# Feed-forward blocks of a token tower: the down product with the gelu tiles stationary, its bias a row that GpSimd adds to x beforehand

## The chip, the cores and the metric

The kernel runs as one launch on one core of one Trainium2 chip. The metric is the time of that launch on the device, in microseconds; the verdict on a change goes by the median of several runs beside runs of the kernel before on the same chip. The engines are named as in the profile: PE is TensorE (PEld its weight loads), DVE is VectorE, ACT is ScalarE, POOL is GpSimd, SP issues the DMAs from DRAM.

## What is computed

Eight sequences of 512 tokens, each token a row of 128 numbers, go through three parts. The change touches the feed-forward blocks of the first two.

```
# token part, once
x = (emb[ids] + pos) * sqrt(128)
r = layer_norm(x + softmax(k q' / sqrt(128)) v)          # gain and bias
h = layer_norm(r + (gelu(r @ w1 + b1) @ w2 + b2))         # w1 128x512, w2 512x128
# four attention layers on layernorm(h)
for i in range(4):
    x = x + (causal_linear_attention(layer_norm(x)) @ wo[i] + bo[i])
    x = x + (gelu(layer_norm(x) @ w1[i] + b1[i]) @ w2[i] + b2[i])
h = h + x
# experts: 8 experts, two passes scaled by the two top gate shares
h = h + sum over passes and experts of gelu(.. @ W1) @ W2 + biases
```

## The kernel before

All five engines run programs written by hand, with semaphores between them; nothing reorders them. x lies in SBUF with tokens on partitions (128 partitions, 4 tiles of 128 tokens to a sequence). The work goes by pairs of sequences, s = 0 and 1, four pairs to a phase. The phases are: attention of the token part; its feed-forward block; then four times linear attention and a feed-forward block; then the experts.

The feed-forward block of one pair has eight slots, u = 0 to 7, four for each sequence (j is the quarter of the 512 hidden features). In `feed_forward` PE issues for slot u first the up product of two slots later (`ff_up`, three matmuls of 128x512 on halves `x_hi` and `x_lo` of the normalised input, since the up product is split into a high and a low part), and then the down product of slot u: w2's block stationary, the gelu tile `g` (hidden features on partitions, 512 tokens) moving, accumulated over four slots in PSUM bank YB[s]. The result y has features on partitions. So ACT reads it, adds b2 as a bias for each partition and writes `yT` (`ff_bias`), PE transposes `yT` back in four 128x128 pieces (`ff_transposes`, into bank TB[s]), and DVE adds the result to x (`residual` in the layers, `tok_sum` in the token part) and takes the statistics of the next layer norm. POOL makes reciprocal deviations from them (`pool_rstd`).

The input of the next pair takes this way: DVE or ACT normalises x into `n` (`prepare`, `tok_input`), PE transposes it after slots 3 (s = 0) and 6 (s = 1) (`norm_transposes`), ACT applies gain and bias into `hT` (`affine`), DVE splits hT into `x_hi` (a cast) and `x_lo` (a subtraction that waits for the cast) in `split_input`, and PE's up products wait for that split. The first up product of the next pair stands ahead of slot 6.

Two further things matter. In each layer POOL splits a quarter of the experts' weights into high and low halves at the start of the feed-forward phase (`w_up_hi`, `w_up_lo`, `w_dn_hi`, `w_dn_lo`, with a tiny addition into `pool_scratch` between a high and a low one). And in the token part DVE's order for one pair is `tok_sum` of s = 1, two `tok_gain`, `split_input` of s = 0, two statistics, `split_input` of s = 1, two `tok_out`, `tok_sum` of s = 0, where `tok_gain` of s = 1 waits for POOL's `inner_rstd` of s = 1. The order of these two engines there is

```
# POOL, loop over pairs          # DVE
tok_rest(pair - 1)               tok_sum(pair - 1, 1); tok_gain(0); tok_gain(1)
tok_first(pair)                  ...; tok_sum(pair, 0)
```

with `tok_first` the reciprocal deviation of s = 0 and `tok_rest` that of s = 1 and what follows it.

## Time and profile before

| what | value |
|---|---|
| runs of the kernel before | 1168.5, 1170.84, 1171.17 us, median 1170.84 |
| profiled execution | span 1171.4 us, 0.56 above that median |
| PE busy | 1063.1 us (91%) |
| DVE busy | 940.0 us (80%) |
| ACT busy | 724.1 us (62%) |
| POOL busy | 704.3 us (60%) |

Of the profiled execution the span, from the first to the last instruction, is all that is given. Busy shares are means over phases with different limits, so the stretches below count for more than this table.

### The profile page before, as it was taken

What the parts mean: (1) busy time and instruction counts of PE and PEld (TensorE: products, weight loads), DVE (VectorE), ACT (ScalarE), POOL (GpSimd) and SP (SyncE); (2) the same over time, 40 slices, a digit from 0 to 9 for tenths busy, and PEclk for the clock granted to TensorE, in tenths of its full rate; (3) what the DMA queues carried; (4) which work ended last, traced back from release to release, by engine and by line L of the source; (5) the groups of instructions that cost most, each with busy time, mean ns of one, the idle gap of its engine ahead of it and who ended that gap; (6) DMA issues with size and microseconds to landing.
All of it is one profiled execution on the core that took longest, in us unless ns stands there. A gap on an engine that the chain in (4) does not pass through costs nothing.

```text
span 1171.4 us, 19566 instructions
## 1 busy us (share of the span) xinstructions
PE 1063.1 (91%) x5408; PEld 747.9 (64%) x5408; DVE 940.0 (80%) x2428; ACT 724.1 (62%) x1280; POOL 704.3 (60%) x961
## 2 busy tenths in 40 slices
PE   5989888698999899888999898999999999999997
PEld 3766655576667766776667665666666666666664
DVE  2788789788657875678657852999999999999997
ACT  2333545465566555655566554777878778777786
POOL 7632266776237542666147523679777777777755
PEclk9999999799999999999999999999999999999999
DMA  5100000000000010001000000000000000000000
GB/s 165 34 1 0 1 0 19 1 0 12 25 19 1 0 37 2 17 0 35 1 19 1 1 1 0 1 1 10 1 9 0 9 9 0 9 0 9 0 10 9
DMA packets 9329, 13.74 MB, mean 12 GB/s; under 512 B 1344, under 2 KB 6848, under 8 KB 9152
## 3 DMA queue, kind: packets, MB, share of 16 engines
q1 hardware_dynamic: 8256, 11.08, 3.0%
q0 software_dynamic: 1024, 2.10, 0.6%
q8 instruction: 19, 0.31, 0.1%
q14 instruction: 30, 0.25, 0.1%
HBM read 11.08 MB, written 2.10 MB: 11 GB/s over the span
## 4 chain that ended last, share of the span: by engine, by line
PE 33%; DVE 32%; issue 20%; POOL 8%; ACT 4%; DVEq 1%; POOLq 1%; DMA 0%; ACTq 0%
DVE hT L999 7%; DVE kT L1018 6%; PE ps L1336 5%; DVE qT L1018 5%; PE ps L264 4%; PE ps L1553 3%; POOL cm L459 2%; POOL rstd L321 2%; ACT pr L1224 2%; PE ps L1386 2%; PE ps L1427 2%; PE ps L1306 2%; PE ps L1307 2%; PE ps L1308 2%; DVE st L619 2%
## 5 line engine op out<-in xcount | busy, mean ns | idle before, releaser
L1223 ACT ACTIVATE pr<-ps,c_moe 128x512 f32<-128x512 f32 x256 | 176.1, 688 | 91.1 <-DVE hT L999 89.3
L1224 ACT ACTIVATE pr<-hT,c_moe 128x512 f32<-128x512 f32 x256 | 182.8, 714 | 0.0
L999 DVE TENSOR_TENSOR hT<-ps,rb 128x512 f32<-128x512 f32 x256 | 173.4, 678 | 2.6 <-PE ps L1518 2.3
L1336 PE MATMUL ps<-g,w_f 128*128 128x512 f32 x320 | 164.9, 597 | 0.0
L1516 PE MATMUL ps<-x_hi,w_up_hi 128*128 (+1 forms) x256 | 157.8, 616 | 1.6 <-issue 1.6
L1108 ACT ACTIVATE g<-ps,w_f 128x512 f32<-128x512 f32 x160 | 108.2, 688 | 63.8 <-PE ps L1308 63.6
L1018 DVE TENSOR_TENSOR qT<-pr 128x512 f32<-128x512 f32 x128 | 134.7, 1052 | 4.2 <-ACT pr L1224 3.4
L320 POOL TENSOR_TENSOR st_ve<-st_var,eps_t 128x4 f32<-128x4 f32 x80 | 16.4, 206 | 199.4 <-DVE st_var L631 199.3
L459 POOL TENSOR_TENSOR cm<-cm 128x136 f32<-128x136 f32 x192 | 90.7, 472 | 64.9 <-DVE cm L864 51.4
L1018 DVE TENSOR_TENSOR kT<-pr 128x512 f32<-128x512 f32 x128 | 123.9, 968 | 4.5 <-ACT pr L1224 3.4
L1306 PE MATMUL ps<-x_hi,w_hi 128*128 128x512 f32 x160 | 103.0, 644 | 12.1 <-DVE x_lo L650 12.1
L1517 PE MATMUL ps<-x_lo,w_up_hi 128*128 (+1 forms) x256 | 100.8, 394 | 0.0
L1518 PE MATMUL ps<-x_hi,w_up_lo 128*128 (+1 forms) x256 | 100.8, 394 | 0.0
L816 DVE TENSOR_TENSOR x<-ps,x 128x512 f32 (+1 forms) x64 | 44.0, 688 | 63.1 <-PE ps L264 51.1
L569 POOL TENSOR_TENSOR hid_hi<-kT,one_t 128x512 fp32r<-128x512 f32 x56 | 59.2, 1056 | 58.2 <-DVE kT L1018 58.1
L1553 PE MATMUL ps<-qT,w_down 128*128 128x512 f32 x176 | 91.2, 600 | 3.2 <-DVE qT L1018 2.6
L572 POOL TENSOR_TENSOR hid_lo<-kT,hid_hi 128x512 fp32r<-128x512 f32 x56 | 90.6, 1618 | 4.4
L1553 PE MATMUL ps<-kT,w_down 128*128 128x512 f32 x144 | 76.9, 616 | 13.7 <-DVE kT L1018 11.2
L1516 PEld LDWEIGHTS ps<-x_hi,w_up_hi 128*128 128x128 f32 x256 | 48.4, 189 | 38.7 <-issue 34.4
L264 PEld LDWEIGHTS ps<-con,n 128*128 128x128 f32 x352 | 43.0, 145 | 46.3 <-issue 41.6
L1066 ACT ACTIVATE hT<-ps,w_f 128x512 f32<-128x512 f32 x40 | 31.0, 777 | 66.6 <-PE ps L264 66.5
L1517 PEld LDWEIGHTS ps<-x_lo,w_up_hi 128*128 128x128 f32 x256 | 48.4, 189 | 36.6 <-issue 32.6
(164 smaller groups left out, 2644.4 us busy)
## 6 DMA issues: line engine op xcount, KB each, us to landing
w_f<-ffn_w SPq DMA_DIRECT2D x5, 515.5 KB, 3.2
w_up<-moe_up SPq DMA_DIRECT2D x4, 512.0 KB, 3.6
out<-h_tok SPq DMA_DIRECT2D x8, 256.0 KB, 2.3
w_down<-moe_down SPq DMA_DIRECT2D x1, 1280.0 KB, 10.8
w_la<-attn_w SPq DMA_DIRECT2D x4, 257.0 KB, 2.7
w_dn<-moe_dn SPq DMA_DIRECT2D x4, 192.0 KB, 4.0
x<-emb,idx POOLq DMA_INDIRECT x32, 2.5
pos_sb<-pos SPq DMA_DIRECT2D x1, 256.0 KB, 2.7
```

Of the source, the lines that this page charges most:

```text
L459: ins = pool.tensor_tensor(cm[s][:, u, 0:CW], cm[s][:, u - 1, 0:CW], cm[s][:, u, 0:CW], ALU.add)
L999: dve.tensor_tensor(z2[u % 2][:, :], bank(MZB[u % 4]), rb[:, turn(b)], ALU.mult).then_inc(mz2_ready, 1)
L1018: dve.tensor_tensor(hid[u % 4][:, :], g1[u % 2][:, :], g2[u % 2][:, :], ALU.add).then_inc(mh_ready, 1)
L1108: act.activation(g[u % 4][:, :], bank(ZB[u % 4]), ACT.Gelu, bias=w_f[:, c:c + 1]).then_inc(g_ready, 1)
L1223: act.activation(g1[u % 2][:, :], bank(MZB[u % 4]), ACT.Gelu, bias=b1)
L1224: act.activation(g2[u % 2][:, :], z2[u % 2][:, :], ACT.Gelu, bias=b1).then_inc(mg_ready, 1)
L1306: pe.matmul(dst, w1_hi[:, w], h_hi[s], start=True, stop=False)
L1336: ins = pe.matmul(bank(YB[s]), w_f[:, FF + j * P:FF + (j + 1) * P], g[u % 4][:, :], start=(j == 0), stop=(j == J - 1))
L1516: pe.matmul(dst, w_up_hi[:, w], x1_hi[:, turn(b)], start=True, stop=False)
L1517: pe.matmul(dst, w_up_hi[:, w], x1_lo[:, turn(b)], start=False, stop=False)
L1518: pe.matmul(dst, w_up_lo[:, w], x1_hi[:, turn(b)], start=False, stop=True).then_inc(mz_ps, 1)
L1553: ins = pe.matmul(bank(MYB), w_down[:, w:w + P], hid[u % 4][:, :], start=(u == 0), stop=(u == E * J - 1))
```

## The change

Each slot's down product turns round: the four 128x128 pieces of the gelu tile become stationary one after the other, and w2's block of 128 columns moves. y then comes out with tokens on partitions, and DVE adds it to x straight from bank YB[s]. `ff_bias`, `ff_transposes` and `yT` in the feed-forward blocks are gone. b2 is loaded as a row that is the same on all partitions (one more small DMA for each block), and POOL adds it to x ahead of the block's residual, two additions of 128x512 for each pair (`add_b2`), placed in its program as the diff shows. A bank YB[s] is now free when DVE has read it, so PE waits for `y_free` at slots 0 and 4, and at the start of the next attention phase. The core of the diff:

```diff
+            def add_b2(pair, s, k):
+                pool.wait_ge(n_ready[s], k + 1)
+                xs_ = x[:, tiles(pair, s), :]
+                add_row(xs_, xs_, b2[:, :]).then_inc(b2_added[s], 1)
...
             tok_first(0)
             with pool.Fori(1, PAIRS - 1) as pair:
+                for s in range(2):
+                    add_b2(pair, s, pair)
                 tok_rest(pair - 1)
                 tok_first(pair)
...
+                pool.wait_ge(d_b2, layer * 16 + 32)
+                ff_b2(0)
                 part = bass.ds(layer * UP_COLS, UP_COLS)
                 pool.wait_ge(d_up, layer * 32 + 32)
...
                     ff_rstd(layer, 0, 0)
                     with pool.Fori(1, PAIRS) as pair:
+                        ff_b2(pair)
                         ff_rstd(layer, pair - 1, 1)
                         ff_rstd(layer, pair, 0)
...
-                dve.wait_ge(yT_ps[s], pair + 1)
-                stp.done(dve.tensor_tensor(nrm[s][:, :, :], bank(TB[s]).rearrange("p (t q) -> p t q", t=T),
+                dve.wait_ge(y_ps[s], pair + 1)
+                dve.wait_ge(b2_added[s], pair + 1)
+                stp.done(dve.tensor_tensor(nrm[s][:, :, :], bank(YB[s]).rearrange("p (t q) -> p t q", t=T),
...
-                    ins = pe.matmul(bank(YB[s]), w_f[:, FF + j * P:FF + (j + 1) * P], g[u % 4][:, :],
-                                    start=(j == 0), stop=(j == J - 1))
+                    if j == 0 and not first:
+                        pe.wait_ge(y_free[s], f)
+                    for t in range(T):
+                        ins = pe.matmul(bank(YB[s])[:, t * P:(t + 1) * P], g[u % 4][:, t * P:(t + 1) * P],
+                                        w_f[:, FF + j * P:FF + (j + 1) * P],
+                                        start=(j == 0 and t == 0), stop=(j == J - 1 and t == T - 1))
...
-                pe.wait_ge(hT_ready[1], k_of(0) + 1)
-                ff_transposes(layer * PAIRS + (PAIRS - 1), 1)
+                pe.wait_ge(y_free[1], layer * PAIRS + PAIRS)
                 queries(0, 1, False)
```

On PE, in the loop over the middle pairs of a block, slots 0 and 1 read before (x_hi, w_hi and so on are the up product's halves, g the gelu tile, yT the biased y):

```order
L1306 MATMUL ps<-x_hi,w_hi 128x512
L1307 MATMUL ps<-x_lo,w_hi 128x512
L1308 MATMUL ps<-x_hi,w_lo 128x512
L1335 REGISTER_ALU
L1336 MATMUL ps<-g,w_f 128x512 [waits g_ready]
L264 MATMUL ps<-con,yT 128x128 [waits yT_ready_1]
L264 MATMUL ps<-con,yT 128x128 x3
L1303 REGISTER_ALU
L1306 MATMUL ps<-x_hi,w_hi 128x512 [waits h_split_1]
```

and now (lines are those of the changed kernel):

```order
L1357 ISA
L1361 MATMUL ps<-w_f,g 128x128 [waits y_free_0,g_ready]
L1361 MATMUL ps<-w_f,g 128x128 x3
L1332 MATMUL ps<-x_hi,w_hi 128x512
L1333 MATMUL ps<-x_lo,w_hi 128x512
L1334 MATMUL ps<-x_hi,w_lo 128x512
L1357 REGISTER_ALU
L1361 MATMUL ps<-w_f,g 128x128 [waits g_ready]
L1361 MATMUL ps<-w_f,g 128x128 x3
L1329 REGISTER_ALU
L1332 MATMUL ps<-x_hi,w_hi 128x512 [waits h_split_1]
```

One matmul of 512 columns has become four of 128, the transposes of yT are gone, and slot 0 has a wait for y_free.

On POOL, at the start of a layer's feed-forward phase, between the last reciprocal deviation of the attention phase and the split of the experts' weights, before:

```order
L322 TENSOR_TENSOR nbias<-st_nmean,rstd 128x4 [waits pool_steps_la_back]
L359 TENSOR_TENSOR w_up_hi<-w_up,one_t 128x1024 [waits d_up]
L315 TENSOR_TENSOR pool_scratch<-one_t 128x4 [waits moe_hi_ready]
L362 TENSOR_TENSOR w_up_lo<-w_up,w_up_hi 128x1024
L359 TENSOR_TENSOR w_dn_hi<-w_dn,one_t 128x384
```

and now (b is the row of b2):

```order
L332 TENSOR_TENSOR nbias<-st_nmean,rstd 128x4 [waits pool_steps_la_back]
L341 TENSOR_TENSOR x<-x,b 128x512 [waits n_ready_0,d_b2]
L341 TENSOR_TENSOR x<-x,b 128x512 [waits n_ready_1]
L369 TENSOR_TENSOR w_up_hi<-w_up,one_t 128x1024 [waits d_up]
L325 TENSOR_TENSOR pool_scratch<-one_t 128x4 [waits moe_hi_ready]
L372 TENSOR_TENSOR w_up_lo<-w_up,w_up_hi 128x1024
L369 TENSOR_TENSOR w_dn_hi<-w_dn,one_t 128x384
```

Two additions stand ahead of the four splits, which keep their order.

On POOL again, in the token part's feed-forward loop, where a round begins, before:

```order
L433 UNCONDITIONAL_BRANCH
L433 ISA
L320 TENSOR_TENSOR st_ve<-st_var,eps_t 128x4 [waits stats_ready_1]
L60 ISA
L321 TENSOR_TENSOR st_rs<-st_ve,mhalf_t 128x4 [waits pool_steps_tf_1]
```

and now:

```order
L452 ISA
L341 ISA [waits n_ready_0]
L341 TENSOR_TENSOR x<-x,b 128x512
L341 ISA [waits n_ready_1]
L341 TENSOR_TENSOR x<-x,b 128x512
L329 ISA
L330 TENSOR_TENSOR st_ve<-st_var,eps_t 128x4 [waits stats_ready_1]
```

The two additions of a pair stand between the reciprocal deviation of s = 0, which ended the round before, and that of s = 1.

## Rows read from the trace of the kernel before

**Rows 1.** Busy time by stretch: token feed-forward, first layer's feed-forward (us, engines, PEclk, DMA)

```profile
126.80:197.00 70.20, 63.96 (x235) 41.39 (x236) 57.47 (x230) 38.63 (x64) 37.82 (x67) 0.93 0.01 1
282.20:337.50 55.30, 54.46 (x212) 34.34 (x212) 37.08 (x148) 29.25 (x45) 18.78 (x30) 1.00 0.06 19
```

**Rows 2.** Timeline of PE, second pair, first layer: start, duration, engine, line

```profile
297.08 1.02 PE L1336 MATMUL ps<-g,w_f 128*128 128x512 f32 x2
298.63 1.02 PE L1336 MATMUL ps<-g,w_f 128*128 128x512 f32 x2
...
300.62 1.02 PE L1336 MATMUL ps<-g,w_f 128*128 128x512 f32 x2
```

**Rows 3.** Timeline of PE, first layer: four 128x128 stationary tiles between up products

```profile
279.05 1.05 PE L1427 MATMUL ps<-w_la,kT 128*128 128x128 f32 x8
...
280.65 1.05 PE L1427 MATMUL ps<-w_la,kT 128*128 128x128 f32 x8
```

**Rows 4.** Timeline of POOL, start of the first layer's feed-forward phase

```profile
286.61 1.97 POOL L359 TENSOR_TENSOR w_up_hi<-w_up,one_t 128x1024 fp32r<-128x1024 f32 x1
...
288.80 2.37 POOL L362 TENSOR_TENSOR w_up_lo<-w_up,w_up_hi 128x1024 fp32r<-128x1024 f32 x1
291.13 1.01 POOL L359 TENSOR_TENSOR w_dn_hi<-w_dn,one_t 128x384 fp32r<-128x384 f32 x1
```

**Rows 5.** Timeline of DVE, the same stretch

```profile
289.20 2.25 DVE L648 CAST x_hi<-hT 128x512 fp32r<-128x512 f32 x1 [0.55 <-ACT hT L1066]
291.49 1.20 DVE L650 TENSOR_TENSOR x_lo<-hT,x_hi 128x512 fp32r<-128x512 f32 x1
...
296.31 0.69 DVE L650 TENSOR_TENSOR x_lo<-hT,x_hi 128x512 fp32r<-128x512 f32 x1
```

**Rows 6.** Timeline of PE, the same stretch

```profile
292.74 0.50 PE L1306 MATMUL ps<-x_hi,w_hi 128*128 128x512 f32 x1 [0.84 <-DVE x_lo L650]
```

**Rows 7.** Timelines of POOL and DVE in the experts, around 744.4

```profile
744.37 1.04 POOL L546 TENSOR_TENSOR nrm<-h_tok,st_rs 128x512 f32<-128x512 f32 x1
...
744.40 1.56 DVE L1018 TENSOR_TENSOR qT<-pr 128x512 f32<-128x512 f32 x1
```

**Rows 8.** Timeline of PE, token feed-forward, second pair

```profile
156.66 0.50 PE L1306 MATMUL ps<-x_hi,w_hi 128*128 128x512 f32 x1 [2.38 <-DVE x_lo L650]
...
157.59 1.91 PE L1336 MATMUL ps<-g,w_f 128*128 128x512 f32 x2
...
...
162.65 1.02 PE L1336 MATMUL ps<-g,w_f 128*128 128x512 f32 x2
```

**Rows 9.** Timeline of DVE, token feed-forward, third round

```profile
166.68 0.16 DVE L631 SCALAR_TENSOR_TENSOR st_var<-st_m,st_dd 128x4 f32<-128x4 f32 x1
...
171.75 2.07 DVE L636 TENSOR_SCALAR aff<-nrm,st_rs,st_nb 128x128 f32<-128x128 f32 x4
```

**Rows 10.** Timeline of POOL, the same round

```profile
169.94 0.28 POOL L320 TENSOR_TENSOR st_ve<-st_var,eps_t 128x4 f32<-128x4 f32 x1 [1.45 <-DVE st_var L631]
...
171.38 0.34 POOL L322 TENSOR_TENSOR st_nb<-st_nmean,st_rs 128x4 f32<-128x4 f32 x1
```

**Rows 11.** Timelines of POOL and DVE, token feed-forward, first pair

```profile
135.99 1.28 POOL L331 TENSOR_TENSOR x<-aff,rows 128x512 f32<-128x512 f32 x1 [1.66 <-DVE aff L642]
...
137.40 0.43 DVE L648 CAST x_hi<-hT 128x512 fp32r<-128x512 f32 x1 [1.49 <-ACT hT L1066]
```

**Rows 12.** Timelines of DVE and PE, from the first layer to the second

```profile
339.35 0.69 DVE L853 TENSOR_TENSOR pr<-ps,qmax 128x512 f32<-128x512 f32 x1
...
340.59 1.06 PE L1379 MATMUL ps<-w_la,hT 128*128 128x128 f32 x8
```

**Rows 13.** Timeline of POOL, gate of the first sequence ahead of the experts

```profile
726.37 0.20 POOL L553 TENSOR_TENSOR gden<-ratio,one_t 128x4 f32<-128x4 f32 x1
...
728.03 1.04 POOL L557 TENSOR_TENSOR nrm<-n,p 128x512 f32<-128x512 f32 x1 [1.47 <-DVE p L842]
```

**Rows 14.** Weight loads of PE, grouped by line: count, busy us, mean ns of one

```profile
L1336 PEld LDWEIGHTS ps<-g,w_f 128*128 128x128 f32 x320 | 59.9, 190 | 13.4
```

More of the change, by code:

```diff
@@ L430, in tok_rest @@
                 stp.close()
+            pool.wait_ge(d_b2, 16)
+            for s in range(2):
+                add_b2(0, s, 0)
             tok_first(0)
             with pool.Fori(1, PAIRS - 1) as pair:
+                for s in range(2):
+                    add_b2(pair, s, pair)
                 tok_rest(pair - 1)
                 tok_first(pair)
+            for s in range(2):
+                add_b2(PAIRS - 1, s, PAIRS - 1)
             tok_rest(PAIRS - 2)
@@ L504, in layer_phases, with ff_b2 @@
                 stp.close()
+                def ff_b2(pair):
+                    for s in range(2):
+                        add_b2(pair, s, layer * (2 * PAIRS) + pair + 2 * PAIRS)
+                pool.wait_ge(d_b2, layer * 16 + 32)
+                ff_b2(0)
                 part = bass.ds(layer * UP_COLS, UP_COLS)
@@ L514, in layer_phases @@
                     with pool.Fori(1, PAIRS) as pair:
+                        ff_b2(pair)
                         ff_rstd(layer, pair - 1, 1)
                         ff_rstd(layer, pair, 0)
+                else:
+                    with pool.Fori(1, PAIRS) as pair:
+                        ff_b2(pair)
             layer_phases(0, first=True)
@@ L886, in attn_residual @@
                     dve.wait_ge(bo_added[s], a + 1)
-                    residual(stp, s, pair)
+                    residual(stp, s, pair, TB[s], t_free)
                 def k_of(pair):
@@ L899, in ff_sum @@
                 def ff_sum(stp, layer, pair, s):
-                    dve.wait_ge(yT_ps[s], layer * PAIRS + pair + (PAIRS + 1))
-                    residual(stp, s, pair)
+                    f = layer * PAIRS + pair + (PAIRS + 1)
+                    dve.wait_ge(y_ps[s], f)
+                    dve.wait_ge(b2_added[s], f)
+                    residual(stp, s, pair, YB[s], y_free)
                 def ff_stats(stp, layer, pair, s):
@@ L1070, in ff_affine @@
                 affine(w_f, 2 * FF, k, s, TB[s] if src is None else src)
-            def ff_bias(f, s):
-                act.wait_ge(y_ps[s], f + 1)
-                act.activation(yT[s][:, :], bank(YB[s]), ACT.Identity, bias=w_f[:, F_COLS - 1:F_COLS]
-                               ).then_inc(yT_ready[s], 1)
             def prepare(k, nxt, s):
@@ L1115, in feed_forward @@
                             prepare(k, 0, s)
-                    if u == 1 and not first:
-                        ff_bias(f - 1, 1)
                     if u == 5:
                         next_affine(k, 0, last, layer)
-                        ff_bias(f, 0)
                     if u == 6 and last == "gating":
@@ L1325, in logits, with feed_forward @@
                 ins.then_inc(gl_ps, 1)
-            def feed_forward(k, f, first=False, last=None):
+            def feed_forward(k, f, freed, first=False, last=None):
                 for u in range(2 * J):
@@ L1363, in _ @@
                 ff_up(0, u)
-            feed_forward(0, 0, first=True)
+            feed_forward(0, 0, 1, first=True)
             with pe.Fori(1, PAIRS - 1) as pair:
-                feed_forward(pair, pair)
-            feed_forward(PAIRS - 1, PAIRS - 1, last="attention")
+                feed_forward(pair, pair, 1)
+            feed_forward(PAIRS - 1, PAIRS - 1, 1, last="attention")
             pe.wait_ge(setup_dve, 1)
@@ L1487, in ff @@
                 def ff(pair, **which):
-                    feed_forward(layer * (2 * PAIRS) + pair + 2 * PAIRS, layer * PAIRS + pair + PAIRS, **which)
-                ff(0, first=True)
+                    feed_forward(layer * (2 * PAIRS) + pair + 2 * PAIRS, layer * PAIRS + pair + PAIRS,
+                                 layer * PAIRS + (PAIRS + 1), **which)
+                ff(0)
                 with pe.Fori(1, PAIRS - 1) as pair:
@@ L1564, in experts @@
                 ins.then_inc(my_ps, 1)
+            for s in range(2):
+                pe.wait_ge(y_free[s], (1 + LAYERS) * PAIRS)
             input_transposes(0)
@@ L1569, in _ @@
             pe.wait_ge(x1_ready, 1)
-            for s in range(2):
-                pe.wait_ge(t_free[s], (1 + 2 * LAYERS) * PAIRS + 1)
             for u in range(lead):
```

62 lines of the change are left out of this document (27 added, 35 removed).

## The prediction

> **What bounds the kernel now.** I first read busy time by stretch. In a layer's feed-forward phase PE works 54.46 of 55.30 us at full granted clock [rows 1], so there each microsecond taken from PE's slots is worth itself. In the token part's feed-forward phase PE works 63.96 of 70.20 us at a clock of 0.93 [rows 1]: it waits. Then PE's timeline, for the cadence of its slots [rows 2, 3] and the waits in front of up products: 0.84 us once at the first pair of each layer [rows 6], 2.38 us in a token round [rows 8]. Last the timelines of DVE and POOL, for what makes x_hi and x_lo late [rows 4, 5], since they are late where PE waits. The experts (the last third of the span) are not touched.
>
> The profiled span is 1171.4 us, 0.56 above the median of the runs; the sum is made on the span and 0.6 taken off.
>
> **The change part by part.**
>
> *Turned down product.* A plain slot lasts 298.63 - 297.08 = 1.55 us, one with the transposes of yT 300.62 - 298.63 = 1.99 [rows 2]. So four transposes cost 0.44. For a down product of four stationary 128x128 pieces between up products the attention phase has the same shape: 280.65 - 279.05 = 1.60 [rows 3], 0.05 above the plain slot. The Trainium skill speaks against that ("TensorE: Matmul & The Clock Gate"): by its "LDWEIGHTS (loading the stationary operand)" a load takes about as many ns as it has columns divided by 1.2, some 107 for 128, and by "The mechanism" it overlaps a matmul in flight only if the two use different groups of rows. By that page I estimate some 0.64 us more in each slot, 103 in all 160; the measured slot of 1.60 does not agree with it. I take 0.05.
>
> Counted from the point where PE restarts in the first pair, a layer's phase has 6 transposes and 26 downs left: 6 x 0.44 - 26 x 0.05 = 1.34 saved, times 4 layers **-5.4**. What is saved ahead of the restart only makes PE wait longer. The bounds are -10.6 (downs at no extra cost) and rival C.
>
> *ACT's bias.* 40 activations go. ACT is not last in any wait of PE in these phases except through hT, which it then serves no later: 0.
>
> *Two additions ahead of the weight split, each layer.* An addition of a row that writes x takes 1.28 us [rows 11], two of them some 2.5. POOL starts w_up_hi at 286.61 in the kernel before [rows 4]; with the additions ahead it starts at about 289.2 and ends 1.97 later at 291.15. In DVE's rows the cast x_hi, begun at 289.20, took 2.25 beside POOL's w_up_lo and ended 0.28 after it (288.80 + 2.37 = 291.17, 291.45 [rows 4, 5]): it got through only when POOL's operation was over. The same cast of 128x512 takes 0.43 where no POOL operation runs [rows 11]. In the changed kernel its hT is ready at about the same 289.2, w_up_hi has just begun, so x_hi ends at 291.15 + 0.28 = 291.43. Next POOL goes on to w_up_lo and DVE to x_lo within some 0.03 us of each other, and who is first decides. A lead of 0.03 was enough in the experts: POOL began at 744.37, DVE's operation on SBUF at 744.40, and that took 1.56 [rows 7] where the same shape takes 0.69 [rows 12]. I take POOL first (w_up_lo follows the wait on w_up_hi's tiny addition, x_lo on x_hi's end, issued 0.04 after it [rows 5]). Then w_up_lo ends at 291.43 + 2.37 = 293.8, x_lo 0.55 after it, as now (x_lo ends at 291.49 + 1.20 = 292.69, 0.55 behind w_dn_hi's end at 292.14 [rows 4, 5]): 294.35. PE restarts at 294.4, against 292.74 [rows 6]: 1.66 late, times 4 **+6.6**. Late next is the whole phase, PE-bound from there.
>
> The rule beside it is in the Trainium skill, "SBUF — State Buffer", section "Who interferes with whom": the port that DVE and GpSimd share is held by the one that issued first. The rows agree with it.
>
> *Clock.* PE's wait there grows from 0.84 plus what it now saves ahead, to some 2.8 us. After the wait of 2.38 us in a token round PE fell to the lower of its two levels, 1.2 GHz, for a while: the pair of down matmuls behind it took 1.91, those at 162.65 took 1.02 [rows 8]. From the up product at 156.66 to slot 0's down product at 162.65 it took 5.99 us [rows 8], where half a plain slot, one with transposes and a plain one make 0.78 + 1.99 + 1.55 = 4.3 [rows 2]. That is 1.67. After the 0.84 us of now there is no such fall: the phase's clock is 1.00 [rows 1]. I count it in three layers of four: **+5.0** (bounds 0 and 6.7).
>
> *Additions of later pairs in a layer.* Three pairs of additions in each of four layers, 12 in all, run while PE works. What they can hold up on DVE is the split of s = 1. Its x_lo is over at 296.31 + 0.69 = 297.0 [rows 5], 4.3 us after PE's restart with s = 0 at 292.74 [rows 6]; PE wants it four slots and one set of transposes after that restart, 4 x 1.60 + 0.44 = 6.8. One addition of 1.28 fits into the 2.5 between: 0, hidden behind PE's slots. Without that cover it is 1.28 for each pair, +15.
>
> *Layer boundaries.* The queries of s = 1 now wait for DVE's residual, which follows DVE's L853 (ends 340.04 [rows 12]) by 0.69 and a semaphore of about 0.1: 340.83, where they began at 340.59 [rows 12]. Three times 0.25 is **+0.75**. Behind them on PE stand the keys of s = 1, which wait for v anyway.
>
> *Gate ahead of the experts.* ACT's bias and PE's transposes leave the chain to the last residual. gate_input now begins at 728.03 after 1.47 of waiting, and the step before it on POOL is over at 726.57 [rows 13]; I take it at 726.9: **-1.1** (bounds -1.46 and 0).
>
> *Token part.* In a round POOL ends the reciprocal deviation of s = 0 at 169.94 - 1.45 = 168.49 and waits those 1.45 us for the statistics of s = 1, whose deviation ends at 171.38 + 0.34 = 171.72 [rows 10]; DVE's gain of s = 1 begins at 171.75 [rows 9]. With the additions between: from the statistics of s = 0 (166.84 [rows 9]) 1.6 for the first, 2.5 for the additions, 1.75 for the second and 0.3 of handing over make 6.2, ending 173.0, +1.3. DVE waits, then x_lo of the next pair is late, for which PE waits already. Three rounds: +3.9. In the first pair an addition begins behind one at 135.99 + 1.28 = 137.27, just ahead of x_hi at 137.40 [rows 11], and delays the split by about 0.7. Together **+4.6**; bounds 0 if POOL's wait swallows all, and +7 if the gain of s = 0 is held too. PE's saved transposes earn nothing here.
>
> *Waits for y_free, DMA of b2.* A bank filled at slot 3 is wanted again five slots, some 8 us, later, and DVE reads it at once; the row is loaded a phase ahead while the queue's share is 0.01 to 0.06 [rows 1]: 0.
>
> Sum: -5.4 + 6.6 + 5.0 + 0.75 - 1.1 + 4.6 = **+10.5**, a span of 1181.9, by the median **1181**.
>
> **Rivals.**
>
> A, not slower: x_lo goes before w_up_lo. Then it ends at 291.47 + 0.7 = 292.17, PE restarts 0.55 earlier than now in each layer and the clock stays: -5.4 - 2.2 + 0.75 - 1.1 + 4.6 = -3.3, 1167.5. For it: the lead is only 0.03, not read from this place. It decides as soon as x_lo is issued before POOL has come through its tiny addition. In two layers of four: +3.6, 1174.4.
>
> B, the additions cost nothing: POOL waits 1.45 in the token rounds [rows 10], and if that covers them and x_lo ends as now, -5.4 + 0.75 - 1.1 = -5.8, 1165. Against it: 2.5 does not fit into 1.45.
>
> C, the change of stationary tiles shows: PE's weight loads take 190 ns each in records [rows 14]; eight in a slot would be 1.52 against the 1.02 of the down product's matmuls [rows 2], +0.5 x 160 = +80, 1250. Against it: the attention phase's slot of 1.60 [rows 3].
>
> D, further additions collide, above all x_lo of s = 1 in the later pairs: +15 at most, 1181 to 1196.
>
> **How the numbers follow.** Forecast 0.45, A in all layers 0.22, in half of them 0.10, B 0.12, D 0.08, C 0.03. The measurement can tell 0.3%, 3.5 us. Faster: B, and half of A, whose -3.3 lies at the border, 0.22. Same: the other half of A and half of its weaker form, 0.17. Slower: the rest, 0.61. The range 1163 to 1190 holds all but C, half of D and the lower end of B. The forecast's own range, between its bounds on clock and token part, is 1176 to 1186.
>
> **What the profile after would show.** Plain slots of the turned down product 1.60 us apart; 1.55 or 2.2 would be wrong. At each layer's start w_up_hi about 2.6 us later, x_hi ending 0.28 behind it, w_up_lo ahead of x_lo, PE waiting some 2.8 us and a granted clock below 1 in the slices behind. If x_lo stands ahead of w_up_lo, rival A holds. In token rounds the second reciprocal deviation 1.3 us later, measured from the statistics of s = 0. gate_input some 1.1 us sooner, measured from the last up product. What would make the prediction wrong most is the order at the port, worth 13.8 us with the clock (2.2 + 6.6 + 5.0).

## The result, and the profile after

The changed kernel took 1182.13 us (median of 4 runs, 1181.18 to 1182.58), the kernel before 1171.01 beside it (4 runs): a ratio of 1.0099, interval 1.0086 to 1.0111. It is slower by about 1%; 1181 was forecast. The sum was near for a reason that its terms don't share: three of them missed and made up for each other. The experiments below are on those.

A run lasts some 1.8 us longer than its span (1182.05 beside a span of 1180.2). So the profiled execution of before, whose span was 1171.4, was itself about 2 us above its median: the medians differ by 11.1 us, the two spans by 8.8 us only. These 8.8 are divided here by PE's up products, from the first of a phase on. "Restart" is the up product ahead of slot 6 of the first pair.

| stretch (us) | before | after | difference |
|---|---|---|---|
| span's start to the token part's first up product | 126.81 | 126.58 | -0.2 |
| that to the first layer's first up product | 151.46 | 159.66 | +8.2 |
| four layers, first up product to restart | 14.47, 14.59, 14.57, 14.47 | 16.01, 16.13, 16.12, 16.01 | +6.2 |
| four layers, restart to last up product | 40.25, 40.24, 40.27, 40.57 | 39.14, 40.47, 39.16, 40.76 | -1.8 |
| last up product to the next layer's first | 73.97, 75.22, 73.77 | 73.38, 73.38, 73.42 | -2.8 |
| last up product to the end | 450.74 | 449.98 | -0.8 |

**The turned down product.** PE's timeline in the first layer (start, duration, engine, line):

```profile
307.46 0.48 PE L1332 MATMUL ps<-x_hi,w_hi 128*128 128x512 f32 x1
...
308.25 1.05 PE L1361 MATMUL ps<-w_f,g 128*128 128x128 f32 x8
309.05 0.48 PE L1332 MATMUL ps<-x_hi,w_hi 128*128 128x512 f32 x1
...
310.65 0.47 PE L1332 MATMUL ps<-x_hi,w_hi 128*128 128x512 f32 x1
```

A slot is 309.05 - 307.46 = 1.59 us, against 1.55 [rows 2]. So the exchange of stationary tiles costs 0.04 us a slot, as the attention phase had shown [rows 3].

**The port at a layer's start.** The same place as [rows 4, 5], POOL first, then DVE, then PE:

```profile
294.57 2.59 POOL L341 TENSOR_TENSOR x<-x,b 128x512 f32<-128x512 f32 x2
297.12 1.88 POOL L369 TENSOR_TENSOR w_up_hi<-w_up,one_t 128x1024 fp32r<-128x1024 f32 x1
...
299.31 2.34 POOL L372 TENSOR_TENSOR w_up_lo<-w_up,w_up_hi 128x1024 fp32r<-128x1024 f32 x1
```

```profile
297.31 1.99 DVE L681 CAST x_hi<-hT 128x512 fp32r<-128x512 f32 x1 [1.31 <-ACT hT L1102]
299.33 2.86 DVE L683 TENSOR_TENSOR x_lo<-hT,x_hi 128x512 fp32r<-128x512 f32 x1
```

```profile
302.25 0.50 PE L1332 MATMUL ps<-x_hi,w_hi 128*128 128x512 f32 x1 [2.60 <-DVE x_lo L683]
```

The additions last 2.59, w_up_hi follows, x_hi ends 0.30 behind it (299.00, 299.30), and then POOL is first by 0.02 (299.31 against 299.33; 0.02 or 0.03 in the other three layers): x_lo lasts 2.86 and PE, which waited 0.84 here [rows 6], waits 2.60.

**The clock behind that wait.** Busy time by stretch, the four us behind each layer's restart (us, PE with its count, PEld, DVE, ACT, POOL, granted clock, DMA share, GB/s):

```profile
302.30:306.30 4.00, 4.00 (x28) 3.70 (x29) 3.17 (x15) 1.73 (x3) 3.05 (x6) 1.00 0.23 56
430.90:434.90 4.00, 4.00 (x18) 3.62 (x19) 2.34 (x13) 0.34 (x1) 3.00 (x5) 0.64 0.20 52
560.90:564.90 4.00, 4.00 (x28) 3.69 (x29) 3.17 (x15) 1.69 (x3) 2.97 (x5) 1.00 0.25 55
689.50:693.50 4.00, 4.00 (x17) 3.73 (x18) 0.56 (x2) 0.10 (x1) 3.92 (x5) 0.57 0.02 4
```

PE fell to 1.2 GHz in the second and the fourth layer (the mean of the stretch is 0.64 and 0.57), behind waits of 2.73 and 2.62; in the first and the third, behind 2.60 and 2.71, it did not.

**The token rounds.** DVE and POOL in the third round, the place of [rows 9, 10]:

```profile
169.07 0.16 DVE L664 SCALAR_TENSOR_TENSOR st_var<-st_m,st_dd 128x4 f32<-128x4 f32 x1
169.81 0.69 DVE L795 TENSOR_TENSOR nrm<-ps,x 128x512 f32<-128x512 f32 x1 [0.57 <-issue]
...
171.44 0.97 DVE L656 TENSOR_TENSOR st_sum<-st 128x4 f32<-128x4 f32 x1
172.33 0.15 DVE L657 TENSOR_TENSOR st_dif<-st 128x4 f32<-128x4 f32 x1
172.41 1.25 DVE L658 TENSOR_TENSOR st_m<-st 128x4 f32<-128x4 f32 x1
...
176.10 1.46 DVE L669 TENSOR_SCALAR aff<-nrm,st_rs,st_nb 128x128 f32<-128x128 f32 x1
```

```profile
171.12 2.52 POOL L341 TENSOR_TENSOR x<-x,b 128x512 f32 x2 [0.25 <-issue]
174.29 0.28 POOL L330 TENSOR_TENSOR st_ve<-st_var,eps_t 128x4 f32<-128x4 f32 x1 [0.66 <-DVE st_var L664]
```

Two steps of DVE's statistics on 128x4 numbers, st_sum and st_m, take 0.97 and 1.25 us, one beside each addition. The gain of s = 1 begins at 176.10, 6.87 us behind the end of the statistics of s = 0 (169.23), where it was 171.75 - 166.84 = 4.91 [rows 9]. POOL was done with its additions at 173.64 and then waited 0.66 for DVE, so what came last was DVE's statistics. Without that hold POOL's own additions would still have kept it until 173.64: by this estimate some 0.66 of the 1.96 us come from the hold at the port and the rest from the additions' place in POOL's order.

PE in the same part:

```profile
158.51 0.79 PE L1332 MATMUL ps<-x_hi,w_hi 128*128 128x512 f32 x1 [3.35 <-DVE x_lo L683]
...
161.66 1.06 PE L266 MATMUL ps<-con,n 128*128 128x128 f32 x4
```

```profile
181.11 0.75 PE L1332 MATMUL ps<-x_hi,w_hi 128*128 128x512 f32 x1 [3.70 <-DVE x_lo L683]
190.15 1.13 PE L1361 MATMUL ps<-w_f,g 128*128 128x128 f32 x8 [2.85 <-DVE st L652]
```

Two things are new. From the restart to the transposes of s = 1 it takes 3.15 us. And at slot 0 PE waits for y_free: 2.85 us here, 2.19 a round earlier, because DVE reads bank YB[0] only behind its two normalisations. A round, restart to restart, takes 181.11 - 158.51 = 22.60, and took 176.61 - 156.66 = 19.95; the round ahead of it takes 18.21 and took 16.80.

**The gate ahead of the experts.** POOL, the place of [rows 13]:

```profile
735.54 0.20 POOL L586 TENSOR_TENSOR gden<-ratio,one_t 128x4 f32<-128x4 f32 x1
736.03 1.04 POOL L590 TENSOR_TENSOR nrm<-n,p 128x512 f32<-128x512 f32 x1 [0.29 <-DVE p L876]
```

The wait ahead of gate_input is 0.29 and was 1.47. Counted from the layers' last up product it starts at 736.03 - 730.22 = 5.81 us, and did at 728.03 - 720.66 = 7.37 [rows 13].

### The profile page after: what moved, and what is told of

Same layout as the page of the kernel before. It is cut to its first block, busy times and chain, and to the rows that moved or that the text cites. A ratio compares the mean times of both kernels' runs of the same rounds, so it can differ in the third digit from the quotient of the medians.

```text
span 1180.2 us, 21278 instructions
## 1 busy us (share of the span) xinstructions
PE 1060.4 (90%) x6208; PEld 824.3 (70%) x6208; DVE 966.1 (82%) x2428; ACT 703.2 (60%) x1240; POOL 761.6 (65%) x1001
## 4 chain that ended last, share of the span: by engine, by line
PE 33%; DVE 29%; issue 19%; POOL 12%; ACT 4%; POOLq 1%; DVEq 1%; DMA 0%; ACTq 0%
DVE hT L1035 6%; DVE kT L1054 5%; PE ps L1361 5%; DVE qT L1054 4%; PE ps L1567 4%; PE ps L266 3%; POOL cm L482 3%; POOL x L341 2%; POOL rstd L331 2%; PE ps L1444 2%; ACT pr L1250 2%; PE ps L1403 2%; PE ps L1332 2%; PE ps L1333 1%; PE ps L1334 1%
## 5 line engine op out<-in xcount | busy, mean ns | idle before, releaser
L1361 PEld LDWEIGHTS ps<-w_f,g 128*128 128x128 f32 x1280 | 170.9, 196 | 20.7 <-issue 5.8
L1361 PE MATMUL ps<-w_f,g 128*128 128x128 f32 x1280 | 172.2, 279 | 5.8 <-DVE st L652 5.0
L1332 PE MATMUL ps<-x_hi,w_hi 128*128 128x512 f32 x160 | 78.5, 491 | 20.5 <-DVE x_lo L683 20.5
L266 PE MATMUL ps<-con,n 128*128 128x128 f32 x352 | 55.8, 285 | 15.4 <-DVE n L715 13.8
```

The source lines that it names most:

```text
L1332: pe.matmul(dst, w1_hi[:, w], h_hi[s], start=True, stop=False)
L1361: ins = pe.matmul(bank(YB[s])[:, t * P:(t + 1) * P], g[u % 4][:, t * P:(t + 1) * P], w_f[:, FF + j * P:FF + (j + 1) * P], start=(j == 0 an ...
```

## The experiments

All times are medians of 4 to 10 runs, beside the kernel before on the same chip (1171.6 to 1171.8 us). The profile of each, one execution, was divided like the table above. "Token part" is from its first up product to the first layer's, "layers" the sum of the four from first to last up product, "falls" the layers in which the granted clock fell behind the restart.

| kernel | us | token part | layers | falls |
|---|---|---|---|---|
| before | 1171.0 | 151.46 | 219.43 | 0 |
| changed | 1182.13 | 159.66 | 223.80 | 2 |
| e1 no additions | 1159.45 | 148.06 | 214.65 | 0 |
| e2 additions behind the splits | 1171.53 | 158.52 | 214.71 | 0 |
| e3 splits wait for x_lo | 1168.30 | 158.35 | 212.25 | 0 |
| e4 token sum early | 1181.89 | 155.82 | 227.06 | 3 |
| e5 token additions moved | 1179.26 | 152.84 | 228.53 | 4 |
| e6 fills for additions (token part) | 1169.00 | 154.12 | 214.67 | 0 |
| e7 e3 and e5 | 1164.46 | 154.37 | 212.27 | 0 |
| e8 e3, e4 and e5 | 1162.93 | 151.67 | 212.26 | 0 |
| e9 x + b2 made in attention, e3 | 1160.67 | 149.41 | 212.28 | 0 |
| e10 e9 and e4 | 1160.23 | 149.30 | 212.27 | 0 |
| e11 before, splits wait for x_lo | 1168.20 | 151.63 | 214.77 | 0 |

The column of the token part holds one thing that no edit here made. PE waits 2.27 us ahead of that part's first up product (3.20 in e9 and e10), and behind it the granted clock fell in some executions and not in others. Busy time of the four us from that product on, in the changed kernel and in e2, whose token part is the same (columns as above):

```profile
126.58:130.58 4.00, 4.00 (x12) 3.24 (x13) 3.79 (x23) 1.95 (x4) 1.22 (x2) 0.57 0.00 0
125.96:129.96 4.00, 4.00 (x23) 3.49 (x24) 3.79 (x23) 2.92 (x6) 1.22 (x2) 1.00 0.00 0
```

The first restart comes 13.72 us behind that product in the one and 12.48 in the other. In e7 and e5, again alike there, it is 12.82 (clock 0.61) and 11.54 (1.00). So some 1.25 us of a difference between two rows can be this fall. The kernels before, changed, e7, e9, e10 and e11 have it (0.57 to 0.63), the others not.

The two theories: the loss comes from the additions of b2, through the places at which they stand against DVE at the port that POOL and DVE share (theory 1); or it comes from the turned product itself, with its wait for y_free in the token part (theory 2).

**e1, no additions.** POOL's 40 additions and the waits for them are left out, so b2 is missing from the output.

```diff
             def add_b2(pair, s, k):
-                pool.wait_ge(n_ready[s], k + 1)
-                xs_ = x[:, tiles(pair, s), :]
-                add_row(xs_, xs_, b2[:, :]).then_inc(b2_added[s], 1)
+                pass
...
-                dve.wait_ge(b2_added[s], pair + 1)
...
-                    dve.wait_ge(b2_added[s], f)
```

> The changed kernel with POOL's 40 additions of b2 left out, and the waits for them (so b2 is missing from the output). Theory 1, the additions are the loss, by where they stand at the port that POOL and DVE share: in each layer PE's up product of slot 6 comes 14.5 us after the phase's first up product as in the kernel before, not 16.0, the clock stays at full in the layers, a token round (restart to restart) lasts about 20.3 us instead of 22.6, and what is left is the gain of the turned product: 1163 to 1166 us. Theory 2, the wait for y_free and the turned product are the loss in the token part: the layers gain as above, but the token part stays 5 to 8 us longer than before: 1169 to 1172.

1159.45 us, ratio to before 0.9898 (0.9882 to 0.9915). So the additions cost 1182.13 - 1159.45 = 22.7 us (of the spans' 22.8, 11.6 lie in the token part, 9.2 in the layers, and 2.0 outside both, where no addition stands), and what is left of the change gains 1171.84 - 1159.45 = 12.4, twice the 5.8 that the prediction had for it without them (-5.4 + 0.75 - 1.1). The layers do as theory 1 said (restart at 14.47, no fall). The token part is 3.4 us shorter than before, with the wait for y_free in it. Theory 2 is out; but the token part's gain was in neither theory. Of the 3.4 us 1.5 lie ahead of the first restart (11.53 for 13.05), where the clock fell in the kernel before and not here; 0.7 and 1.1 lie in the two rounds from restart to restart (16.07 for 16.80, 18.81 for 19.95). PE at the second restart:

```profile
152.85 0.50 PE L1320 MATMUL ps<-x_hi,w_hi 128*128 128x512 f32 x1 [1.19 <-DVE x_lo L673]
...
154.54 0.60 PE L266 MATMUL ps<-con,n 128*128 128x128 f32 x4
...
160.52 1.39 PE L1349 MATMUL ps<-w_f,g 128*128 128x128 f32 x8 [3.09 <-DVE st L642]
161.56 0.77 PE L1320 MATMUL ps<-x_hi,w_hi 128*128 128x512 f32 x1
...
162.99 1.85 PE L1349 MATMUL ps<-w_f,g 128*128 128x128 f32 x8
164.55 0.53 PE L1320 MATMUL ps<-x_hi,w_hi 128*128 128x512 f32 x1
```

and the transposes of s = 1 at the same restart of the kernel before, on PE, with the step of DVE that comes of them:

```profile
159.29 1.06 PE L264 MATMUL ps<-con,n 128*128 128x128 f32 x4
```

```profile
161.20 0.43 DVE L648 CAST x_hi<-hT 128x512 fp32r<-128x512 f32 x1 [1.38 <-ACT hT L1066]
```

Now PE waits 1.19 at the restart and 3.09 at slot 0 for y_free, and the slow clock comes behind slot 0 (a slot there takes 164.55 - 161.56 = 2.99 us). The transposes of s = 1 start 1.69 us behind the restart; before, with 2.38 of waiting and the slow clock right there [rows 8], it took 159.29 - 156.66 = 2.63, and DVE stood 1.38 us for hT, which it doesn't here. So in the rounds PE's waiting, and the slow clock with it, stands at slot 0, a place that DVE's chain does not pass; e10 below takes the wait for y_free away.

**e2, additions behind the splits (layers only).**

```diff
-                pool.wait_ge(d_b2, layer * 16 + 32)
-                ff_b2(0)
                 part = bass.ds(layer * UP_COLS, UP_COLS)
...
                 split(w_dn_hi[:, part], w_dn_lo[:, part], w_dn[:, :], moe_hi_ready, 2 * layer + 2, moe_split, 1)
+                pool.wait_ge(d_b2, layer * 16 + 32)
+                ff_b2(0)
```

> In the layers the first pair's two additions stand behind the four splits of the experts' weights instead of ahead of them; the token part is untouched. Theory 1 (the order at the shared port ahead of x_lo): PE's restart at slot 6 is back at 14.5 us behind the phase's first up product, 1.5 sooner in each layer, and no fall of the clock behind it: 1171 to 1173 us. Rival: the additions now collide with the split of s = 1 and hold back the first pair's residual, which gives 1 to 2 us of it back in each layer: 1175 to 1180.

1171.53 us, ratio 1.0000 (0.9990 to 1.0011), as theory 1 had it: the restart is at 14.47 to 14.57 again, the waits there are 1.07 to 1.17, the clock does not fall, and nothing is given back behind it (39.14 to 39.18 from restart to last up product). The layers are 9.1 us shorter, of which 6.2 are the restarts and 2.9 the two falls.

**e3, splits wait for x_lo (layers only).**

```diff
                 ff_b2(0)
+                pool.wait_ge(h_split[0], layer * PAIRS + (PAIRS + 2))
                 part = bass.ds(layer * UP_COLS, UP_COLS)
```

> In the layers POOL waits, behind the first pair's two additions, until DVE has written x_lo of s = 0, and only then splits the experts' weights. Theory 1: x_hi takes 0.43 and x_lo 0.69 us, PE does not wait at slot 6 at all (13.2 us behind the first up product instead of 16.0), the clock stays: 2.8 us in each layer and the falls, 1165 to 1168 us. Rival: the splits, now 1.3 us later, hold back the split of s = 1, which PE then waits for: 1170 to 1176.

1168.30 us, ratio 0.9967 (0.9955 to 0.9980). DVE and POOL in the first layer:

```profile
295.50 0.43 DVE L682 CAST x_hi<-hT 128x512 fp32r<-128x512 f32 x1 [1.31 <-ACT hT L1103]
295.96 0.69 DVE L684 TENSOR_TENSOR x_lo<-hT,x_hi 128x512 fp32r<-128x512 f32 x1
```

```profile
292.76 2.59 POOL L341 TENSOR_TENSOR x<-x,b 128x512 f32<-128x512 f32 x2
296.73 1.89 POOL L369 TENSOR_TENSOR w_up_hi<-w_up,one_t 128x1024 fp32r<-128x1024 f32 x1 [1.38 <-DVE x_lo L684]
```

The time is 0.3 above the theory's range and below the rival's. x_lo takes 0.69 instead of 2.86 and PE has no wait left at slot 6 (13.15 to 13.17). Of the 2.8 to 3.0 us that each layer gains there, 0.6 to 0.9 are given back later (39.72 to 39.99 from restart to last up product, 39.14 in e1). The loss is smaller than the rival said, and it is not where the rival had it: no up product waits for a split, but in three layers a down product waits 0.30 to 0.56 for y_free. The later splits do hold up DVE's statistics (in the first layer one step on 128x4 numbers takes 2.35 beside w_up_lo); that these waits come of it is not shown.

**e4, token sum early.** DVE's addition for s = 0 and the release of the bank stand ahead of the split of s = 1; the statistics stay.

```diff
+                tok_add(first_sum, pair, 0)
+                dve.memset(mark[0][:, :], 0.0).then_inc(y_free[0], 1)
                 if not last:
                     split_input(pair + 1, pair + 1, 1)
...
-                tok_sum(stp, pair, 0)
+                stats(first_sum, 0, lambda t: nrm[0][:, t, :], pair + PAIRS)
```

> In the token part DVE's addition of y and x for s = 0 (and the release of the bank by it) stands ahead of the split of s = 1, where DVE waits for hT anyway, instead of behind the two normalisations; the statistics stay. Theory 1 (the additions of b2 lengthen the chain of DVE and POOL, the wait for y_free is covered by it but for the last round): a round 0.7 us shorter, PE's waits of 2.2 to 2.9 us at slot 0 gone, in all 2 to 4 us: 1178 to 1180. Theory 2 (the wait for y_free is what costs in the token part): 6 to 8 us: 1174 to 1176.

1181.89 us, ratio to before 1.0082 (1.0065 to 1.0099): nothing gained in the time. Both theories had forecast less, 1178 to 1180 and 1174 to 1176. In the profile the token part is 3.8 us shorter, of which 1.2 is the clock at its start; the 2.6 behind the first restart are inside theory 1's 2 to 4. But the layers, whose code is the same, are 3.3 us longer, with the clock falling in three of them:

```profile
426.80:430.80 4.00, 3.98 (x16) 3.69 (x16) 2.37 (x13) 0.00 (x0) 3.03 (x5) 0.50 0.20 50
558.40:562.40 4.00, 4.00 (x17) 3.76 (x18) 2.34 (x13) 0.45 (x1) 3.00 (x5) 0.61 0.25 56
688.60:692.60 4.00, 3.91 (x16) 3.65 (x17) 0.70 (x3) 0.00 (x0) 3.92 (x5) 0.57 0.00 0
```

Read as above, 0.50, 0.61 and 0.57 are the second, third and fourth layer; in the first it is 1.00.

**e5, token additions moved.** The pair's additions stand behind the two to h_tok; those of the first pair ahead of the attention block's last deviations.

```diff
             def tok_rest(pair, then):
...
                     tok_bias(pair, s)
+                for s in range(2):
+                    add_b2(then, s, then)
                 for s in range(2):
                     tok_out_rstd(stp, pair, s)
```

> In the token part POOL's additions of b2 for a pair stand behind its two additions to h_tok, where it waits for DVE's statistics, instead of between the reciprocal deviations of s = 0 and s = 1; those of the first pair stand ahead of the last deviations of the attention block. The layers are untouched. Theory 1 (an addition holds up DVE's two-operand steps in the statistics of s = 1 at the shared port): those steps are back at 0.17 us each from 0.97 and 1.25, the gain of s = 1 begins 4.9 us behind the end of the statistics of s = 0 instead of 6.9, the token part 8 to 11 us shorter: 1171 to 1174 us. Rival: in any place on POOL's queue they cost the same, since the later deviations and statistics are then held up instead: half of that at most, 1176 to 1180.

1179.26 us, ratio 1.0069 (1.0052 to 1.0087), in the rival's range. The token part is 6.8 us shorter, 1.2 of it by the clock at its start, less than the 8 to 11 expected, and 4.7 us went to the layers again, where the clock now fell in all four. The gain of s = 1 begins 4.98 us behind the statistics of s = 0, so the old collision is gone; but a new one is there, which the rival had:

```profile
174.87 0.15 DVE L656 TENSOR_TENSOR st_dif<-st 128x4 f32<-128x4 f32 x1
174.94 1.24 DVE L657 TENSOR_TENSOR st_m<-st 128x4 f32<-128x4 f32 x1
```

The same step, in the next statistics, now takes 1.24 beside the second addition, and POOL's deviations behind it wait for it (0.56).

**e6, port or order.** Like e1, but where two additions stood in the token part POOL fills an unread buffer, so that it is busy and reads nothing (b2 is missing from the output).

```diff
             with pool.Fori(1, PAIRS - 1) as pair:
-                for s in range(2):
-                    add_b2(pair, s, pair)
+                pool.memset(idle_w[:, :], 0.0)
                 tok_rest(pair - 1)
```

> Like the kernel without additions (b2 is missing from the output), but in the token part POOL fills a buffer that nobody reads, 128x2304, at each place where it made two additions: it is as busy as with them by an estimate, but reads nothing. Theory 1 (the port: an addition reads and blocks DVE's two-operand steps): the statistics of s = 1 stay at 0.17 us a step, and only a POOL fill that is over later than these statistics costs: within 2 us of the kernel without additions, 1159 to 1162. Rival (the place in POOL's order: the deviation of s = 1 comes later whatever stands ahead of it): 1.3 us in each of three rounds and more, 1163 to 1167, with DVE's steps at 0.17.

1169.00 us, ratio 0.9979 (0.9968 to 0.9990), more than either theory gave: the token part is 6.1 us longer than without additions, and 2.5 more of the spans' difference of 8.5 lie behind the last up product, in code that is the same in both. POOL and DVE in the third round:

```profile
166.96 2.02 POOL L445 MEMSET idle_w<- 128x2304 f32 x1
169.29 0.28 POOL L327 TENSOR_TENSOR st_ve<-st_var,eps_t 128x4 f32<-128x4 f32 x1 [0.31 <-DVE st_var L651]
```

```profile
167.10 0.17 DVE L643 TENSOR_TENSOR st_sum<-st 128x4 f32<-128x4 f32 x1
...
167.26 0.16 DVE L645 TENSOR_TENSOR st_m<-st 128x4 f32<-128x4 f32 x1
167.54 1.47 DVE L648 TENSOR_SCALAR st_nmean<-st_sum 128x4 f32<-128x4 f32 x1
```

The fill lasts 2.02 us, not the 2.5 of the additions. The steps that an addition holds up (st_sum, st_m) pass it at 0.17; the next one, st_nmean, which multiplies by a constant and takes 0.17 beside no operation, is held until the fill is over. So this kernel did not tear port and order apart as it was meant to: it blocked another step of the same statistics, and POOL waited 0.31 for DVE again. What it shows is that the kind of POOL's operation decides which of DVE's are held. The Trainium skill states that in "SBUF — State Buffer", section "Who interferes with whom": a DVE instruction with two inputs in SBUF contends with a GpSimd instruction that reads SBUF but not with one that only writes, and casts and tensor_scalar can run in modes that take the shared pair of ports. Both halves agree with these rows (st_m 0.16 beside the fill and 1.25 beside an addition; st_nmean 1.47 beside the fill).

**e7, e3 and e5 together.**

> The token additions moved and the splits of the experts' weights waiting for x_lo of s = 0 in one kernel. Theory 1: the two gains lie in different phases and add: 1182 - 10 - 14 gives 1157 to 1161 us, faster than the kernel before by about 1%. Rival: the additions cost something wherever they stand, 1163 to 1167.

1164.46 us, ratio 0.9940 (0.9926 to 0.9953): inside the rival's range, above the theory's. The layers are as in e3; without the wait at slot 6 no clock fell there, so that the token part's gain reaches the end. The token part is 154.37 - 148.06 = 6.3 us longer than without additions; 1.3 of that is the clock at its start, so some 5.0 us of the additions' cost stay.

**e8, e3, e4 and e5 together.**

> As the kernel with both moved, and DVE's addition of y and x for s = 0 early as in the run that had it alone. Theory: without PE's wait for y_free at slot 0 its whole wait falls ahead of slot 6, the clock falls on the way to hT of s = 1, which DVE waits for, and the 0.7 us of each round are lost again: within 2 us of the kernel with both moved. Rival: the wait for y_free costs by itself, 2 to 4 us faster than it.

1162.93 us, ratio 0.9926 (0.9912 to 0.9939), 1.5 less than e7, inside the theory's 2 us; the token part is 2.7 shorter in the profile, of which 1.3 is the clock at its start and 1.4 the rounds. The slow clock takes back a part of what the early sum gives: one round is 0.7 shorter (15.45 for 16.13), the next, in which PE waits 5.10 at slot 6, is not (20.12 for 20.07).

**e9, the sum with b2 made in the attention block.** POOL writes x + b2 into h_tok, which is unused until a pair's last step, and DVE adds y to that; with e3's wait.

```diff
+            def add_b2_tok(pair, s):
+                pool.wait_ge(tok_r[s], pair + 1)
+                add_row(h_tok[:, tiles(pair, s), :], x[:, tiles(pair, s), :], b2[:, :]).then_inc(b2_added[s], 1)
...
             with pool.Fori(1, PAIRS) as pair:
                 attn_rstd(pair - 1)
                 for s in range(2):
                     attn_ln(pair - 1, s)
                     attn_input(pair, s)
+                for s in range(2):
+                    add_b2_tok(pair - 1, s)
...
-                                           x[:, tiles(pair, s), :], ALU.add))
+                                           h_tok[:, tiles(pair, s), :], ALU.add))
```

> POOL writes x + b2 of the token part into h_tok, which is unused until then, already in the attention block (for the last pair behind x_lo of the second pair), and DVE adds y to that; no addition stands in the token rounds. In the layers the splits wait for x_lo as before. Theory 1 (the additions cost by standing in the rounds, where DVE's chain has no slack): the token part falls from 158.4 us (first up product to the first layer's) to 148 to 150, as in the kernel without additions: 1157 to 1161 us. Rival (POOL's additions cost as much in the attention block, where DVE is as busy): 1162 to 1168.

1160.67 us, ratio 0.9909 (0.9894 to 0.9924), as the theory had it. The token part is 149.41, and from its first restart on it lasts 136.49 us, where it is 145.94 in the changed kernel and 136.53 without additions: in the rounds nothing of their cost is left. The third round's statistics of s = 1:

```profile
167.84 0.17 DVE L660 TENSOR_TENSOR st_sum<-st 128x4 f32<-128x4 f32 x1
167.92 0.16 DVE L661 TENSOR_TENSOR st_dif<-st 128x4 f32<-128x4 f32 x1
168.00 0.16 DVE L662 TENSOR_TENSOR st_m<-st 128x4 f32<-128x4 f32 x1
```

Part of it is given back in the attention block: PE's wait ahead of the token part's first up product is 3.20 us here and in e10, and 2.27 in all other kernels. That product is at 127.46 us, and at 126.61 in e10, 125.25 in e1.

**e10, e9 with the early sum.**

> As the run before it in this list, and DVE's addition of y for s = 0 early. By what it gave with the additions moved: 0 to 2.5 us less, 1156 to 1160. Rival: without the wait at slot 0 the clock falls ahead of slot 6 and takes it back, 1160 to 1163.

1160.23 us, ratio 0.9912 (0.9898 to 0.9926): not to be told from e9, and in the rival's range. PE at the third restart, e10 first, then e9:

```profile
173.69 0.79 PE L1340 MATMUL ps<-x_hi,w_hi 128*128 128x512 f32 x1 [4.92 <-DVE x_lo L687]
```

```profile
175.47 0.50 PE L1336 MATMUL ps<-x_hi,w_hi 128*128 128x512 f32 x1 [1.68 <-DVE x_lo L687]
```

With the wait for y_free gone (3.18 in e9), PE waits 4.92 at slot 6, the granted clock in the four us behind it is 0.50, and the transposes of s = 1 come 3.15 behind the restart, 1.69 in e9. So the wait and the slow clock do move back onto the way to hT in that round, as the rival had it. What is lost by that is about what the early sum gains: the two rounds are 0.75 and 0.20 shorter, the rest of the token part 0.82 longer (102.22 for 101.40), 149.30 in all against 149.41. This and e9 are the fastest kernels here that compute the whole, about 0.9% faster than the kernel before.

**e11, the kernel before with e3's wait:** the one added line of e3, and nothing else.

> The kernel before with one wait more: POOL's splits of the experts' weights wait for x_lo of s = 0 in each layer. Says how much of the gain belongs to the changed kernel. Theory: PE's waits of 0.84 to 0.96 us go, four times, and 0.6 of each is given back by the split of s = 1, as in the changed kernel with that wait: 1 to 4 us faster than the kernel before. Rival: it is worth as much as there, 10 us and more.

1168.20 us, ratio 0.9968 (0.9958 to 0.9978). The kernel before gains 3.4 us from it, inside the theory's 1 to 4, but nothing is given back (40.23 to 40.54 from restart to last up product, as before). So the turned product, with its additions out of the way, is worth 1168.2 - 1160.7 = 7.5 us here.

## Why the prediction was right, and where it was not

*The total.* 1181 against 1182.13, by a sum of +10.5 where the medians differ by 11.1 and the spans by 8.8. The difference of these two is in the base: the profiled execution of before was some 2 us above its median, since a run lasts 1.8 us longer than its span; it was taken as 0.56 above. In which stretch those 2 us lie is not known, so each difference below carries that doubt.

*Turned down product, right.* 1.59 a slot for 1.60, +0.04 for +0.05. From the restart to the last up product it gives 40.25 - 39.14 = 1.11 in each of three layers and 40.57 - 39.14 = 1.43 in the last (39.14 is the stretch in e1 and e2, where no clock falls), 4.8 in all for the 5.4 predicted. The estimate from the Trainium skill's "TensorE: Matmul & The Clock Gate", 103 us more by "The mechanism", does not agree with the measured slot; it took up one condition of that section, different row groups, and left out the other, a load into the background weight buffer.

*Two additions ahead of the split, right in mechanism and size.* Each step came as written, down to POOL's lead of 0.02 for the 0.03; +1.54 a layer for +1.66. e2 takes it away by order alone, e3 takes away the wait of the kernel before as well.

*The clock, in kind right, in size too large.* +5.0 was counted for falls in three layers of 1.67 each; the profile has two, 40.47 - 39.14 = 1.33 and 40.76 - 39.14 = 1.62, together 2.95. It is the least settled term: with the layers' code the same and waits of 2.60 to 2.73, e4 has three falls worth 6.3 and e5 four worth 7.7. What decides whether a wait is followed by a fall was not found.

*Later pairs' additions at nothing, right.* No slot behind the restart shows a wait; e1, e2 and the changed kernel have the same 39.14 to 39.18 where no clock falls.

*Layer boundaries, the step right and its surroundings missed.* The queries of s = 1 begin 3.29 us behind those of s = 0 and began 3.05 behind them, +0.24 for +0.25. But the queries of s = 0 themselves begin 0.67 sooner behind the last up product (3.88 for 4.55), since the last slots lose a set of transposes too, and the second boundary loses 1.3 more: there the kernel before has DVE standing still for no wait,

```profile
469.72 0.69 DVE L852 TENSOR_REDUCE qmax<-ps 128x32 f32<-128x512 f32 x1 [2.82 <-issue]
```

where the changed kernel's DVE waits for PE:

```profile
476.35 0.69 DVE L886 TENSOR_REDUCE qmax<-ps 128x32 f32<-128x512 f32 x1 [3.73 <-PE ps L1396]
```

That stall is in e11 as well (75.26 us there); its cause stays open. So -2.8 stands where +0.75 was predicted.

*Gate, right in kind.* The wait went from 1.47 to 0.29, -1.2 for -1.1; counted from the last up product gate_input begins 1.56 sooner, a little beyond the bound of 1.46. What of it reaches the end is not told apart: from the last up product to the end it is 449.98 for 450.74, and 452.72 in e11, whose code there is that of before.

*Token part, the step that failed: "+4.6", and in it "PE's saved transposes earn nothing here" and the wait for y_free at 0.* It measured +8.2. Of it the first pair's share was about right (restart at 12.48 us in e2 and 11.53 in e1, both at full clock, so 0.95 for the 0.7), and the first round's too (18.21 for 16.80, +1.4 for +1.3). The next round (+2.65) and the rest from the third restart to the layers (105.13 for 101.66, +3.5) were not. Three things stand in the step's place. First, without the additions the token part is 3.4 us shorter than before (e1; 1.5 of it ahead of the first restart, by the clock), so the additions cost 11.6 and not 4.6; by e2 and e3, without the fall of the clock at the start, 10.3 to 10.5. Second, the way: POOL's two deviations with additions between them were to take 6.2 us and took 6.87, but what was late was DVE's statistics, held at the port by 0.97 + 1.25 - 0.34 = 1.9 us, with POOL waiting the last 0.66 of it for them. That an addition blocks DVE's steps had been applied to x_hi and x_lo, and not to the small steps of the statistics. Third, a round's restart falls on a longer wait (3.35 for 2.38), the slow clock lasts through slot 6, and hT of s = 1 comes 0.5 later (3.15 for 2.63 to the transposes). The wait for y_free was put at 0 because DVE reads a bank at once; in the token rounds it does not, and PE waits 2.2 to 2.9 us. The early sum, which takes that wait away (but for 0.95 us once in e8), gave 2.6 us (e4) and 1.4 (e8) behind the first restart; it also takes DVE's addition of 0.7 a round off its chain, and the two are not told apart.

*The rivals.* A (x_lo first at the port) was wrong by 0.02 us. B (the additions are free) is the reverse of e1. C (the stationary tiles show) is excluded by the slot. D (more collisions) came in the token part's statistics, not in the layers where it was placed.

So the forecast's price for the port ahead of x_lo was near (6.6 for 6.2), its price for the token part was too low by 3.6, and the clock and the boundaries were too high by 2 and 3.5. Together they are 1.7 us too high on the spans, and the base, some 2 us off, hides that: that the total came within 1.1 us is luck.

## What to carry to other kernels

An operation that is moved to a helper engine to free the critical one is paid at the port that it shares: look, beside its own time, for every operation of the other engine that it stands next to, the smallest included, since a step of 0.17 us took 1.25 beside an addition. Put it into a stage where nothing urgent stands beside it (e9), or let it wait until the urgent step is over (e3): here that turned a loss of 1% into a gain of 0.9%, of which 0.3% were to be had without the change (e11). And judge a small edit by its stage as well as by the total: e4 and e5 shortened theirs by 3.8 and 6.8 us (1.2 of each by a fall of the clock that was absent) and the total by 0.2 and 2.9, because in another stage, whose code they left alone, the clock fell more often; why is open.

## What the runs showed of the hardware that was not expected

- When POOL and DVE both have work ready for the port, a lead of 0.02 or 0.03 us gave POOL the whole of its operation, in all four layers: x_lo took 2.86 us for 0.69. Between two additions of POOL two of DVE's steps got through (of two additions from 171.12 to 173.64, 1.27 and 1.29 us long, the second began at 172.3; st_sum and st_dif are over at 172.48, and st_m is held by the second).
- Which DVE step is held depends on POOL's operation: additions of POOL hold two-operand steps (0.97, 1.25), a fill holds the step with a constant (1.47) and lets two-operand steps pass (0.16).
- Behind waits of PE of 2.60 to 2.73 us with the same code the granted clock fell in two, three or four of the four layers (changed kernel, e4, e5); behind waits of 1.07 to 1.19 (e1, e2) in none. Ahead of the token part, behind the same wait of 2.27, it fell in four kernels (before, changed, e7, e11) and not in seven.
- Where PE's waiting stands decides what the slow clock behind it delays: in e9, with 1.68 us at slot 6 and 3.18 at slot 0, hT's transposes of s = 1 begin 1.69 us behind the restart; in e10, with 4.92 at slot 6 alone, 3.15.
